# Routing gates in two instructions on two engines, two expert numbers loaded earlier, and new orders in attention

## The chip, the cores and the metric

The kernel runs on one core of a Trainium2 chip. Its engines are TensorE (PE in the rows; PEld are its weight loads), VectorE (DVE), ScalarE (ACT), GpSimd (POOL) and SyncE (SP). Each runs its own stream of instructions in order and waits on semaphores that others raise. The metric is the device time of one execution in microseconds (us). Rows come from one profiled execution; its span is the time from the first to the last instruction.

## The reference, cut to what matters

Four batches of 512 tokens of width 256. First cross-attention over 512 context rows, then a mixture of eight experts of which each token takes two.

```python
x = x + xattn(layernorm(x), ctx)        # q, k, v; softmax(q k^T / 16) v
n = layernorm(x)
probs = softmax(n @ Wr.T)               # 8 experts
top_v, top_i = top_k(probs, 2); top_v = top_v / sum(top_v)
for e in range(8):
    w_e = sum(where(top_i == e, top_v, 0))
    out += (gelu(n @ W1[e].T + b1[e]) @ W2[e].T + b2[e]) * w_e
x = x + out
```

## The kernel before, in words

**Two stages.** Attention goes batch by batch (b = 0 to 3), in four tiles of 128 queries (q). For each: `scores` (TensorE), `row_max` (VectorE), `soft` (ScalarE, exponentials), `turn_probs` (TensorE transposes), `take_turned` (ScalarE copies them to SBUF), `attend` (TensorE), `residual` (VectorE adds to x and takes the moments). Around that stand, per batch, the first normalization (`ln1_moments`, `ln1_apply` on VectorE, the root in `rsqrt(0, b)` on GpSimd), `values` and `queries`, the second normalization (`aggregate`, `rsqrt(1, b)`, `ln2_apply`), and the router: `turn_normal`, `logits` (TensorE), `route_choice` (twelve small operations of VectorE that find the two best experts), `second_exps`, `route_gates`, `ranks` (TensorE counts), `route_places`. Routed rows are written to a table in memory, `rows`, by expert: `rows_hi` (ScalarE) and `split_low` (GpSimd) turn a batch's normalized rows into two halves of 16 bits, `tokens` adds their numbers, and `send_rows(b, k)` scatters them from GpSimd, four indirect DMAs of 128 rows each for a batch's first (k = 0) or second choice.

Beside this, the experts' weights are prepared. Sixteen units (each 1 MB: the first or second matrix of an expert) are loaded in turn by SyncE into six places; `square` (ScalarE) sums their squares, `add_all` and `scale` make a power of two of it, `high` (ScalarE, two on GpSimd, one on VectorE) writes the high 16 bits, and `low(u)` (VectorE) the low ones. `LOW_ORDER` lists the units in the order of their `low`; a place is loaded anew when its `low` is done.

**The experts.** 39 tiles of 128 rows; tile t belongs to one expert whose number is read from the table `expert_of` into a register by each engine. The first nine tiles (`EARLY`) hold rows of batches 0 and 1 and start when `early_tables` is done and those rows are sent; the tables of the rest are made by `late_tables_1` to `_3` on VectorE between the tiles. On TensorE a tile has eight steps (t, m): `hidden` makes six products of the first layer, `second` three of the second layer for the tile before; the second layer lags ten steps, so `second` of tile 0 begins at step (1, 2). ScalarE takes `gelus`, two steps to a quarter; VectorE's `split` makes two 16-bit halves of them, half a tile at a time; `result` undoes the scales and adds the bias; ScalarE's `weigh(t - 2)` multiplies by the row's gate into one of four buffers y2; GpSimd's `scatter(t)` adds the rows to the output, one after another.

**Gates.** A row of `rows` carries three numbers behind its data: the first gate, the second, and its first choice. `mark(t)` on GpSimd compares the choice with the tile's expert (`rank_of`) and makes the gate by three instructions; `fresh` is zero for rows that a tile repeats from another.

**What sets the order.** It is written out by hand for each engine, as a list of calls; TensorE's loop in attention, and batch 3's `turn_normal`, `logits` and `ranks` among the expert tiles, are part of that.

## Time and profile before

| | us |
|---|---|
| median of 3 runs (lowest to highest) | 368.94 (368.29 to 372.85) |
| profiled execution, own time | 368.67 |
| its span | 366.9 |
| TensorE busy | 332.0 (90%) |
| ScalarE busy | 241.7 (66%) |
| VectorE busy | 225.6 (61%) |
| GpSimd busy | 214.1 (58%) |

Attention takes the span's first 128 us; the first expert product is at 130.86 us; the last product of TensorE ends at 353.5 us. The shares are means over stages with different limits: what an engine's saving is worth is read in the stretch where another engine waits for it.

### The profile page before, as it was taken

How to read it: one execution, taken by the hardware profiler on the slowest of the kernel's cores; microseconds unless marked ns; L12 is line 12 of the kernel's file. 1: busy time of each engine (PE TensorE's matmuls, PEld its weight loads, DVE VectorE, ACT ScalarE, POOL GpSimd, SP SyncE). 2: the span in 40 equal slices, each digit the busy share in tenths (PEclk: the TensorE clock that was granted, in tenths of full speed). 3: DMA queues.
4: the chain of work that ended last, by engine and by line, in shares of the span. 5: the costliest groups of instructions: out<-in, count | busy, mean ns of one | idle time of the engine just before them, and what ended most of it. 6: DMA issues, size and time to landing. Idle time of an engine off the chain costs nothing.

```text
span 366.9 us, 10330 instructions
## 1 busy us (share of the span) xinstructions
PE 332.0 (90%) x3428; PEld 285.3 (78%) x3428; DVE 225.6 (61%) x520; ACT 241.7 (66%) x493; POOL 214.1 (58%) x248
## 2 busy tenths in 40 slices
PE   7879999989899777898799999999999999999950
PEld 7637758757657577786699999999999999999940
DVE  3156789889789985584665555555465555555530
ACT  1569889999776645364667666766776676667620
POOL 5525905018858458857766666666557655665631
PEclk9999999999999989899999999999999999999995
DMA  7994566656802375322458443443344234422221
GB/s 251 361 364 140 216 238 222 222 169 193 283 32 87 60 197 108 89 51 84 102 74 83 52 59 48 60 59 39 56 59 59 34 59 59 50 29 30 32 29 14
DMA packets 51602, 40.85 MB, mean 111 GB/s; under 512 B 29248, under 2 KB 47296, under 8 KB 51424
## 3 DMA queue, kind: packets, MB, share of 16 engines
q1 hardware_dynamic: 41024, 26.97, 27.3%
q0 software_dynamic: 7584, 10.57, 16.8%
q10 hardware_dynamic: 2944, 2.66, 2.2%
q8 instruction: 30, 0.49, 0.5%
q14 instruction: 20, 0.16, 0.1%
HBM read 22.40 MB, written 12.66 MB: 96 GB/s over the span
## 4 chain that ended last, share of the span: by engine, by line
PE 58%; DMA 12%; DVE 11%; issue 6%; POOL 5%; ACT 3%; another core or an unknown queue 1%; SPq 1%; POOLq 1%; DVEq 0%; ACTq 0%
PE o_ps L791 20%; PE s_ps L774 12%; PE t_ps L774 11%; DMA out<-y,meta 8%; PE o_ps L657 4%; DMA x_sb<-x 4%; PE s_ps L638 3%; PE proj L604 2%; PE proj L625 2%; POOL rows L479 2%; DVE w2h L1097 2%; DVE w1l L1194 1%; ACT w2h L866 1%; PE t_ps L648 1%; DVE negmax L1134 1%
## 5 line engine op out<-in xcount | busy, mean ns | idle before, releaser
L515 POOL DMA_INDIRECT out<-y,meta x39 | 67.1, 1719 | 66.3 <-DMA out<-y,meta 32.7
L1464 DVE TENSOR_SCALAR gh<-g,up 128x512 f16<-128x512 f32 x78 | 39.2, 502 | 83.3 <-ACT g L1035 81.0
L1035 ACT ACTIVATE g<-s_ps,b_sb,down 128x128 f32<-128x128 f32 x156 | 62.7, 455 | 40.1 <-PE s_ps L774 39.7
L1035 ACT ACTIVATE g<-t_ps,b_sb,down 128x128 f32<-128x128 f32 x156 | 62.7, 454 | 36.8 <-PE t_ps L774 21.6
L791 PE MATMUL o_ps<-w2h,gh 128*128 x312 | 85.4, 274 | 1.1 <-issue 0.7
L791 PE MATMUL o_ps<-w2l,gh 128*128 x312 | 85.3, 274 | 0.6 <-issue 0.6
L791 PE MATMUL o_ps<-w2h,gl 128*128 x312 | 85.5, 274 | 0.3 <-issue 0.3
L774 PE MATMUL s_ps<-xs,w1h 128*128 128x128 f16 x624 | 62.1, 221 | 5.4 <-issue 5.1
L774 PE MATMUL t_ps<-xs,w1h 128*128 128x128 f16 x624 | 61.3, 222 | 0.0
L1466 DVE SCALAR_TENSOR_TENSOR gl<-g,up,gh 128x512 f16<-128x512 f32 x78 | 58.6, 751 | 2.8
L774 PEld LDWEIGHTS s_ps<-xs,w1h 128*128 x624 | 48.4, 99 | 10.1 <-issue 6.7
L774 PEld LDWEIGHTS t_ps<-xs,w1h 128*128 x624 | 48.7, 100 | 3.8
L479 POOL DMA_INDIRECT rows<-send,place x32 | 39.0, 1219 | 19.3 <-issue 8.9
L531 POOL TENSOR_SCALAR gates<-meta,rank_of,fresh 128x1 f32<-128x1 f32 x39 | 40.6, 1041 | 6.4 <-PE o_ps L657 5.0
L774 PE MATMUL s_ps<-xs,w1l 128*128 128x128 f16 x312 | 43.8, 221 | 0.4 <-issue 0.4
L774 PE MATMUL t_ps<-xs,w1l 128*128 128x128 f16 x312 | 43.4, 221 | 0.0
L791 PEld LDWEIGHTS o_ps<-w2h,gl 128*128 128x128 f16 x312 | 30.6, 98 | 4.7 <-issue 1.1
L791 PEld LDWEIGHTS o_ps<-w2h,gh 128*128 128x128 f16 x312 | 30.7, 98 | 2.6 <-issue 1.6
L657 PE MATMUL o_ps<-v_sb,probsT 128*128 128x256 f32 x128 | 30.6, 382 | 1.8 <-ACT probsT L853 1.8
L791 PEld LDWEIGHTS o_ps<-w2l,gh 128*128 128x128 f16 x312 | 30.6, 98 | 0.6 <-issue 0.5
L638 PE MATMUL s_ps<-ctx_sb,qT 128*128 128x512 f32 x64 | 29.8, 597 | 1.3 <-ACT qT L838 0.9
L657 PEld LDWEIGHTS o_ps<-v_sb,probsT 128*128 128x128 f32 x128 | 23.1, 190 | 5.0 <-ACT probsT L853 2.5
(191 smaller groups left out, 545.6 us busy)
## 6 DMA issues: line engine op xcount, KB each, us to landing
staged<-W1T SPq DMA_DIRECT2D x6, 1024.0 KB, 4.8
staged<-W2T SPq DMA_DIRECT2D x3, 1024.0 KB
w1h<-W2T SPq DMA_DIRECT2D x3, 1024.0 KB
x_sb<-x SPq DMA_DIRECT2D x4, 512.0 KB, 4.0
w1l<-W1T SPq DMA_DIRECT2D x2, 1024.0 KB, 11.7
w2l<-W2T SPq DMA_DIRECT2D x2, 1024.0 KB, 11.1
out<-x_sb ACTq DMA_DIRECT2D x4, 512.0 KB
rows<-send POOLq DMA_DIRECT2D x8, 130.0 KB, 6.4
```

Source lines behind the costliest of these rows:

```text
L479: pool.indirect_dma_start(out=rows, out_offset=bass.IndirectOffsetOnAxis(ap=place[:, b, k, q:q + 1], axis=0), in_=send[b % 2][:, q, :], in ...
L515: pool.indirect_dma_start(out=out, out_offset=bass.IndirectOffsetOnAxis(ap=meta[:, t % META, 3:4].bitcast(I32), axis=0), in_=y2[:, t % YR, ...
L531: nc.gpsimd.tensor_scalar(gates[:, v, 0:1], choice, rank, fresh[:, t:t + 1], ALU.is_equal, ALU.mult).then_inc(marked, 1)
L604: i = nc.tensor.matmul(bank[:, h * D:(h + 1) * D], ctx_sb[:, t, k * P:(k + 1) * P], wv_sb[:, t, :], start=(t == 0), stop=(t == 1))
L625: i = nc.tensor.matmul(bank[:, 0:LQ], fold[:, t, c * P:(c + 1) * P], normT[:, t, :], start=(t == 0), stop=(t == DC - 1))
L638: i = nc.tensor.matmul(s_ps[n % 2][:, 0:LK], qT[:, c, q * P:(q + 1) * P], ctx_sb[:, c, :], start=(c == 0), stop=(c == DC - 1))
L657: i = nc.tensor.matmul(o_ps[n % 2][:, 0:D], probsT[:, n % 2, k, :], v_sb[:, k, :], start=(k == 0), stop=(k == KT - 1))
L774: i = nc.tensor.matmul(h_ps[m // MQ][:, (m % MQ) * TR:(m % MQ + 1) * TR], first_weight(w, c, m, e), xs[:, t % XR, half, c, :], start=(k == ...
L791: i = nc.tensor.matmul(y_ps[t % 2][:, 0:D], l[:, t % 2, m, :], second_weight(w, m, e), start=(m == 0 and k == 0), stop=(m == MC - 1 and k ...
L1035: i = nc.scalar.activation(g[:, t % 2, m, :], h_ps[s][:, (m % MQ) * TR:(m % MQ + 1) * TR], ACT.Gelu, bias=b1_sb[:, bass.ds(e, 1), m:m + 1] ...
L1464: nc.vector.tensor_scalar(gh[:, u, m, :], g[:, u, m, :], by, None, ALU.mult).then_inc(g_high, 1)
L1466: nc.vector.scalar_tensor_tensor(out=gl[:, u, m, :], in0=g[:, u, m, :], scalar=by, in1=gh[:, u, m, :], op0=ALU.mult, op1=ALU.subtract).the ...
```

## The change

Seven things, all in one step. (1) `route_gates` sends the difference of the two gates with the row, by one operation more, so that `mark` needs two instructions; it has a place for each tile's gates and no longer waits for earlier tiles. (2) Tiles 0 to 8 are marked on GpSimd, 9 to 38 by `late_mark` on VectorE. (3) TensorE reads the first two experts' numbers ahead of `attend(3, 3)`. (4) `turn_normal`, `logits` and `ranks` of batch 3 move among the expert tiles. (5) The orders on ScalarE, VectorE and GpSimd in attention are new, with `LOW_ORDER` and SyncE's load of unit 15. (6) On GpSimd the last sends stand otherwise among the marks and the first three scatters. (7) The stores of batches 2 and 3 move to tiles 3 and 7.

```diff
-LOW_ORDER = (0, 1, 2, 5, 3, 4, 6, 7, 9, 8, 11, 10, 13, 12, 14, 15)
+LOW_ORDER = (0, 1, 3, 2, 5, 4, 6, 9, 7, 8, 10, 11, 13, 12, 14, 15)
...
             load_unit(13)
+            load_unit(15)
             load_ctx(3)
             load_unit(14)
-            load_unit(15)
...
+            def mark(t):
+
+                if t == 0:
+
+                    pool.wait_ge(o_full, NT)
+                pool.wait_ge(tables_ready, 1)
+                pool.wait_ge(meta_in[t % META], meta_landed(t))
+                more, second, choice = (meta[:, t % META, k:k + 1] for k in range(3))
+                nc.gpsimd.tensor_scalar(gates[:, t, 0:1], choice, rank_of[:, t:t + 1], more, ALU.is_equal,
+                                        ALU.mult).then_inc(marked, 1)
+                pool.wait_ge(marked, t * 2 + 1)
+                nc.gpsimd.tensor_scalar(gates[:, t, 1:2], gates[:, t, 0:1], second, None, ALU.add).then_inc(marked, 1)
...
             for t in range(TILES):
                 if t == EARLY:
                     pool.wait_ge(stored, 16 * B)
-                if t + 2 < TILES:
-                    mark(t + 2)
-                if t == 0:
-                    send_rows(2, 1)
-                if t == 1:
-                    tokens(3)
-                if t == 2:
-                    send_rows(3, 1)
                 scatter(t)
                 if t == 0:
                     second_exps(3)
+                    mark(5)
+                    send_rows(2, 1)
+                    send_rows(3, 0)
                 if t == 1:
-                    send_rows(3, 0)
+                    mark(6)
+                    send_rows(3, 1)
+                    mark(7)
+                    mark(8)
...
                 if not last:
                     turn_x(b + 1)
+                else:
+                    pe.wait_ge(tables_ready, 1)
+                    e_of = {0: expert(0), 1: expert(1)}
                 attend(b, 3)
...
             pe.wait_ge(low_ready, UNITS - 1)
-            e_of = {0: expert(0), 1: expert(1)}
...
-                if (t, m) == (2, 2):
+                if (t, m) == (1, 4):
                     turn_normal(B - 1)
-                if (t, m) == (2, 3):
+                if (t, m) == (2, 1):
                     logits(B - 1)
-                if (t, m) == (2, 7):
+                if (t, m) == (2, 4):
                     ranks(B - 1)
...
-                nc.vector.tensor_tensor(to[:, :, D + 1], second_exp[:], to[:, :, D], ALU.mult)
+                link(nc.vector.tensor_tensor(to[:, :, D + 1], second_exp[:], to[:, :, D], ALU.mult))
+                nc.vector.tensor_tensor(to[:, :, D], to[:, :, D], to[:, :, D + 1], ALU.subtract)
...
+            def late_mark(t):
+
+                if t < EARLY:
+                    return
+                n = (t - EARLY) * 2
+                dve.wait_ge(meta_in[t % META], meta_landed(t))
+                more, second, choice = (meta[:, t % META, k:k + 1] for k in range(3))
+                nc.vector.tensor_scalar(gates[:, t, 0:1], choice, rank_of[:, t:t + 1], more, ALU.is_equal,
+                                        ALU.mult).then_inc(late_marked, 1)
+                dve.wait_ge(late_marked, n + 1)
+                nc.vector.tensor_scalar(gates[:, t, 1:2], gates[:, t, 0:1], second, fresh[:, t:t + 1], ALU.add,
+                                        ALU.mult).then_inc(late_marked, 1)
...
             e_of = {0: expert(0)}
-            aggregate(1, 3, stats2_ready, ln2_var)
             dve.wait_ge(low_ready, lows_to(14))
             split(0, 0, e_of[0])
-            route_places(2)
+            ln2_apply(3)
```

Of the new orders three places follow, as the built programs have them.

**TensorE at the end of attention**, before and then now: L657 (now L651) is `attend`, L682 to L687 (now L676 to L681) are batch 2's `ranks`, the loads of `expert_of` read the two experts' numbers, L774 (now L769) is the first tile's `hidden`.

```order
L648 MATMUL t_ps<-ident,probs 128x128 x4
L657 MATMUL o_ps<-v_sb,probsT 128x256 x8
L682 MATMUL proj<-chosen,before 128x32
L684 MATMUL proj<-chosen,ones 128x24
L684 MATMUL proj<-chosen,ones 128x16
L684 MATMUL proj<-chosen,ones 128x8
L687 MATMUL proj<-chosen,ones 128x8 x4
L748 TENSOR_LOAD expert_of
L748 ISA x2
L748 TENSOR_LOAD expert_of
L748 ISA x2
L763 ISA x2
```

```order
L642 MATMUL t_ps<-ident,probs 128x128 x4
L651 MATMUL o_ps<-v_sb,probsT 128x256 x4
L698 TENSOR_LOAD expert_of
L698 ISA x2
L698 TENSOR_LOAD expert_of
L698 ISA x2
L651 MATMUL o_ps<-v_sb,probsT 128x256 x4
L676 MATMUL proj<-chosen,before 128x32
L678 MATMUL proj<-chosen,ones 128x24
L678 MATMUL proj<-chosen,ones 128x16
L678 MATMUL proj<-chosen,ones 128x8
L681 MATMUL proj<-chosen,ones 128x8 x4
```

The two loads now stand between the third and the fourth `attend` of batch 3, and the first expert product follows the ranks directly.

**VectorE around the choice of batch 2**, before and then now: from L1222 (now L1219) on it is the end of `route_choice(2)`; before it, behind the early tables, came the third row maximum, the low half of unit 12, a residual and the fourth row maximum. Now the choice begins right behind the third row maximum. L1194 (now L1191) is `low`, L1147 (now L1144) `residual`, L1134 (now L1131) `row_max`.

```order
L1222 TENSOR_TENSOR picked<-picked,rank 128x32
L1223 TENSOR_REDUCE second<-picked 128x4
L1224 TENSOR_TENSOR second_one<-rank,second 128x32
L1225 TENSOR_TENSOR chosen<-first_one,second_one 128x32
L1147 SCALAR_TENSOR_TENSOR x_sb<-o_ps,rowinv,x_sb 128x256
L1150 BN_STATS stats<-x_sb 128x6
L1194 SCALAR_TENSOR_TENSOR w1l<-staged,up,w1h 128x2048
```

```order
L1219 TENSOR_TENSOR picked<-picked,rank 128x32
L1220 TENSOR_REDUCE second<-picked 128x4
L1221 TENSOR_TENSOR second_one<-rank,second 128x32
L1222 TENSOR_TENSOR chosen<-first_one,second_one 128x32
L1191 SCALAR_TENSOR_TENSOR w1l<-staged,up,w1h 128x2048
L1131 TENSOR_REDUCE negmax<-s_ps 128x1
L1138 RECIPROCAL rowinv<-rowsum 128x1
L1144 SCALAR_TENSOR_TENSOR x_sb<-o_ps,rowinv,x_sb 128x256
```

The low half of unit 12 and the fourth row maximum moved behind the choice.

**GpSimd in batches 0 to 2**, before and then now: L444 and L446 (now L445 and L447) are `rsqrt`, L479 (now L493) `send_rows`, L470 (now L471) `split_low`, L463 (now L464) `tokens`. The first pair of each piece is `rsqrt(1, 1)`.

```order
L444 TENSOR_SCALAR vare<-mv 128x4
L446 TENSOR_TENSOR rstd<-vare,half 128x4
L479 DMA rows<-send,place 17408x260 x4
L463 IOTA send 128x4
L470 TENSOR_TENSOR send<-w2h,send 128x4x256
L444 TENSOR_SCALAR vare<-mv 128x4
L446 TENSOR_TENSOR rstd<-vare,half 128x4
L479 DMA rows<-send,place 17408x260 x4
```

```order
L445 TENSOR_SCALAR vare<-mv 128x4
L447 TENSOR_TENSOR rstd<-vare,half 128x4
L464 IOTA send 128x4
L471 TENSOR_TENSOR send<-w2h,send 128x4x256
L445 TENSOR_SCALAR vare<-mv 128x4
L447 TENSOR_TENSOR rstd<-vare,half 128x4
L493 DMA rows<-send,place 17408x260 x8
```

The first four sends of batch 0 moved behind `rsqrt(0, 3)`, the root for batch 3's first normalization.

## Rows read from the trace of the kernel before

**Rows 1.** Windows: busy us of each engine (instructions), then clock, DMA share, GB/s.

```profile
200.00:240.00 40.00, 40.00 (x545) 37.94 (x544) 21.74 (x39) 26.90 (x69) 26.95 (x34) 1.00 0.44 55
```

**Rows 2.** Chain of waits, near its end: start us, us, what.

```profile
353.91 3.89 DMA out<-y,meta
```

**Rows 3.** Timeline of TensorE: start us, us, instruction [idle before, and what ended it].

```profile
79.84 1.09 PE L612 MATMUL proj<-ident,w2h 128*128 128x128 f32 x8 [0.98 <-DVE w2h L1097]
...
96.07 1.09 PE L612 MATMUL proj<-ident,w2h 128*128 128x128 f32 x8 [1.49 <-DVE w2h L1097]
...
107.12 3.68 PE L638 MATMUL s_ps<-ctx_sb,qT 128*128 128x512 f32 x8
...
125.88 1.99 PE L657 MATMUL o_ps<-v_sb,probsT 128*128 128x256 f32 x8 [1.52 <-ACT probsT L853]
...
130.86 0.60 PE L774 MATMUL s_ps<-xs,w1h 128*128 128x128 f16 x4 [2.80 <-issue]
...
136.20 0.27 PE L791 MATMUL o_ps<-w2h,gh 128*128 x1
...
145.30 0.92 PE L671 MATMUL proj<-wr_sb,normT 128*128 128x8 f32 x7 [1.84 <-ACT normT L836]
...
147.08 0.27 PE L791 MATMUL o_ps<-w2h,gh 128*128 x1
...
151.90 0.27 PE L774 MATMUL s_ps<-xs,w1h 128*128 128x128 f16 x2
...
176.25 0.22 PE L774 MATMUL s_ps<-xs,w1h 128*128 128x128 f16 x1 [1.02 <-issue]
...
180.29 0.39 PE L774 MATMUL s_ps<-xs,w1h 128*128 128x128 f16 x4
```

**Rows 4.** Timeline of VectorE, from batch 3's first normalization to the first split.

```profile
94.56 1.46 DVE L1097 TENSOR_SCALAR w2h<-x_sb,mv,rstd 128x256 f32<-128x256 f32 x4 [1.63 <-POOL rstd L446]
...
108.26 1.38 DVE L1097 TENSOR_SCALAR w2h<-x_sb,mv,rstd 128x256 f32<-128x256 f32 x4
...
120.53 2.48 DVE L1209 TENSOR_TENSOR less_top<-lg,top 128x32 f32<-128x32 f32 x1
123.05 0.19 DVE L1210 SCALAR_TENSOR_TENSOR picked<-less_top,rank 128x32 f32<-128x32 f32 x1
...
133.45 0.38 DVE L1092 BATCH_NORM_AGGREGATE mv<-stats 128x2 f32<-128x6 f32 x4 [0.50 <-DVE stats L1150]
134.78 0.49 DVE L1464 TENSOR_SCALAR gh<-g,up 128x512 f16<-128x512 f32 x1 [0.95 <-ACT g L1035]
```

**Rows 5.** Timeline of GpSimd, sends and a split in attention.

```profile
87.12 2.52 POOL L479 DMA_INDIRECT rows<-send,place  x1 [0.30 <-issue]
...
109.13 1.14 POOL L479 DMA_INDIRECT rows<-send,place  x1 [1.70 <-DVE place L1256]
...
116.96 2.57 POOL L479 DMA_INDIRECT rows<-send,place  x1 [0.30 <-issue]
...
120.80 2.15 POOL L470 TENSOR_TENSOR send<-w2h,send 128x1024 f16<-128x1024 f32 x1
```

**Rows 6.** Windows with the lower granted clock; columns as in rows 1.

```profile
132.00:134.00 2.00, 2.00 (x21) 2.00 (x20) 1.29 (x7) 1.08 (x3) 1.18 (x4) 0.50 0.46 115
148.00:150.00 2.00, 2.00 (x18) 1.75 (x16) 1.69 (x10) 0.00 (x0) 1.39 (x3) 0.50 0.50 134
```

**Rows 7.** Chain of waits at the start of the experts.

```profile
128.37 2.49 issue
```

**Rows 8.** Groups by line and shape: count, busy us, mean ns, idle before.

```profile
L1194 DVE SCALAR_TENSOR_TENSOR w1l<-staged,up,w1h 128x2048 f16<-128x2048 f32 x6 | 14.1, 2343 | 0.0
```

**Rows 9.** Timeline of ScalarE, the high rows of batch 2.

```profile
118.61 1.05 ACT L888 ACTIVATE send<-w2h 128x1024 f16<-128x1024 f32 x1
```

**Rows 10.** Timeline of VectorE, start of the choice of batch 3.

```profile
147.49 0.19 DVE L1208 TENSOR_REDUCE top<-lg 128x4 f32<-128x32 f32 x1 [2.84 <-issue]
```

**Rows 11.** The page's groups of instructions: first instruction of a mark.

```profile
L531 POOL TENSOR_SCALAR gates<-meta,rank_of,fresh 128x1 f32<-128x1 f32 x39 | 40.6, 1041 | 6.4 <-PE o_ps L657 5.0
```

More of the change, by code:

```diff
@@ L171, in build @@
             [("probsT", [P, 2, KT, P])],
-            [("y1", [P, 2, D]), ("again", [P, TILES]), ("gates", [P, YR, 3]), ("rest", [P, 2 * D - TILES - 3 * YR])])
+            [("y1", [P, 2, D]), ("again", [P, TILES]), ("gates", [P, TILES, 2]), ("rest", [P, 2 * D - 3 * TILES])])
         wr_sb = sb("wr_sb", [P, DC, E])
@@ L504, in _ @@
             split_low(2)
+            mark(0)
+            mark(1)
+            tokens(2)
+            rsqrt(1, 3, ln2_var, ln2_rstd)
+            send_rows(2, 0)
+            mark(2)
+            mark(3)
+            split_low(3)
+            tokens(3)
+            mark(4)
             def scatter(t):
@@ L940, in _ @@
             square(2)
+            take_turned(0, 1)
             soft(0, 2)
-            take_turned(0, 1)
             square(3)
+            take_turned(0, 2)
             soft(0, 3)
-            take_turned(0, 2)
+            high(1)
+            take_turned(0, 3)
             square(4)
-            take_turned(0, 3)
-            high(1)
             turned_rows("xt", 1)
-            high(2)
+            square(5)
             take(("v", 1, 0), *value_tile(1, 0))
@@ L953, in _ @@
             take(("v", 1, 1), *value_tile(1, 1))
-            square(5)
+            high(2)
             queries(1)
@@ L1378, in _ @@
             low(1)
-            low(2)
+            low(3)
             scale(0, "end")
```

184 lines of the change are left out of this document (83 added, 101 removed).

## The prediction

> **What bounds the kernel now.** I read the windows first. From 200 to 240 us, and alike on to 320, TensorE is busy in every microsecond at the full clock: 545 products, 72 to a tile, in 40 us, which makes 5.3 us a tile and 0.66 us for each of its eight steps [rows 1]. The three engines beside it are half to two thirds busy, so no saving on them moves the end there. The last rows of the chain of waits are scatters of the last tiles, which start when TensorE has delivered [rows 2]. So the end is TensorE's end plus a tail of some 13.5 us (last product 353.5, span 366.9), and a change pays only where TensorE waits or runs slowly, before about 180 us.
>
> The TensorE timeline shows where [rows 3]. In attention it waits 0.98 us at 79.84 and 1.49 us at 96.07, both times for VectorE's normalized rows, then 1.52 us at 125.88 for the last transposed probabilities. The first expert product comes after 2.80 us of waiting at 130.86. The first output product of the experts, which needs tile 0's gelu split by VectorE, is at 136.20. The router's product of batch 3 waits 1.84 us at 145.30. Tile 3 begins at 151.90 and tile 7 at 180.29: 28.4 us for four tiles, where tiles otherwise take 21.2. So 7.2 us go there, mostly in "issue", a wait for nothing that the profile shows (1.02 us at 176.25 is the longest).
>
> VectorE sets the handover. It works from 94.56 to 134.78 nearly without a pause [rows 4]: what it waited for at 94.56 was GpSimd's root of batch 3, queued behind four sends of routed rows (one of them 2.52 us [rows 5]) and a split; and at 120.53 one subtraction of 128x32 took 2.48 us where its neighbours take 0.19, while GpSimd's split of batch 2's rows ran from 120.80 to 122.95 [rows 4, 5].
>
> TensorE's granted clock is at the lower level, 1.2 GHz, in two stretches, around 132 to 134 and 148 to 150 [rows 6], each behind a wait and thin work. A step of the experts takes 0.66 us at the full clock and twice that at the lower, and each stretch holds about 3.4 us of products at the lower: some 1.7 us lost in each.
>
> **The change part by part.** The two expert numbers: in the chain, 2.49 us of issue stand between VectorE's last low half for unit 14, at 128.37, and the first expert product [rows 7]. They move ahead of attention's last product, where TensorE waits 1.52 us for ScalarE anyway and where the sequencer can run ahead of the product before; I cost them at nothing there, at most 2.49 - 1.52 = 1.0 us, and gain up to 2.49 for TensorE's own start. But that start is not what counts next: the first output product needs VectorE's split.
>
> Attention up to batch 3. On GpSimd the root for batch 3's first normalization now stands ahead of the sends, and on VectorE the second normalization of batch 1 ahead of its places. The two waits of 0.98 and 1.49 us should go, 2.47 us. ScalarE now squares unit 15 before it takes batch 3's queries, so that TensorE waits some 0.7 us more for them than now. Net 1.75 us: batch 3's scores begin at 105.4 instead of 107.12 [rows 3] and the first row maximum can start at 107.25. Before, VectorE begins the same list of work, with the second normalization of batch 2, at 108.26 [rows 4], right behind batch 1's places. Gain 1.0 us.
>
> VectorE's list from there. By start-to-start times in its timeline: four row maxima at 0.62 (2.5), scaling 0.6, normalization 1.4, four reciprocals 0.4, the early tables 4.25, the choice 2.56, three low halves at 2.27, a little under their busy time as they overlap their neighbours [rows 8] (6.8), gates with one operation more 0.84, four residuals with moments at 0.86 (3.4), aggregation 0.3: 23.1 us, so 107.25 becomes 130.35 if nothing blocks it, against 133.75 now [rows 4].
>
> Does it get blocked? ScalarE needs 2.0 us from batch 3's third row maximum until it has sent batch 2's high rows (the exponentials, some 0.9, then the rows, 1.05 [rows 9]), and the split on GpSimd starts on that if the eight sends before it are through. Before, they ran from 109.13 to 120.80, with one of 2.57 us that met a low half of VectorE [rows 5]; without that 1.6 us they take 10.1 and, begun at 107.2, end at 117.3. VectorE's new order puts the choice of batch 2, some 2.6 us of small operations like the one that took 2.48, right behind that row maximum (115.5 to 118.15). So the split, ready at about 117.5, again falls into the choice, and I take the same block: 2.48 - 0.19 = 2.3 us less what is left of a gap, 2.1. At the other end, no block, it is 0. The Trainium skill, page "SBUF — State Buffer", section "Who interferes with whom", says that a VectorE instruction with two SBUF inputs and a GpSimd instruction that reads SBUF exclude each other for a whole instruction, whichever comes first. The 2.48 us here agrees; by that rule a split that comes after the choice would wait behind the low half instead, and VectorE would lose nothing.
>
> So the aggregation ends at 132.45. The places of batch 2 (0.97) now stand ahead of the first split; before, that room was a wait of 0.95 us for gelu [rows 4], so I count it fully against the change, with 0.5 for VectorE's own expert number. Split from 133.95 to 135.2: the first output product comes at 135.2 instead of 136.20, gain 1.0 us. TensorE, free earlier, will wait some 1.9 us there in place of the 2.80.
>
> Tiles 1 and 2. From 136.20 to tile 3 at 151.90 TensorE takes 15.7 us. The work in it: 13.5 steps of 0.66 (8.95), transposes 0.9, the router's product 1.75, ranks 0.25, together 11.85; the rest is 1.84 of waiting, 1.7 of lower clock and small gaps. The transposes now stand in step 4 of tile 1 and the router's product five steps later, so ScalarE's two copies fit between, and the 1.84 goes, the second slow stretch with it. The ranks move from step 7 to step 4 of tile 2, two steps (2.0 us with the halves) behind the router's product; but VectorE's choice began at 147.49 [rows 10], 0.4 us after that product's end at 147.08 [rows 3], and takes 2.56, and now tile 0's result comes ahead of it too (0.5). So a new wait of some 1.45 us at the ranks (0.4 + 0.5 + 2.56 - 2.0). 11.85 + 1.45 = 13.3: gain 2.4 us.
>
> Tiles 3 to 6. The three last groups of four sends move between the scatters of tiles 0, 1 and 2, closer together. The 7.2 us have no shown cause and I leave them. Bounds: gone (gain 7.2), or one output store more beside them, as the stores of batches 2 and 3 both fall here now (loss 1.7, the wait at 176.25 and its neighbour).
>
> The gates. 39 x 3 operations of GpSimd, the first of each averaging 1.04 us [rows 11], become 9 x 2, and 60 on VectorE at about 0.2 us. TensorE is the bound there; VectorE idles 83.3 us before its 78 casts. Nothing either way; if that cover were gone, 0.4 us a tile. The tail is the same.
>
> Sum, against the profiled execution's own 368.67 us (the median of the three runs is 368.94): 368.67 - 1.0 - 2.4 = **365.3 us**.
>
> **The rivals.** *VectorE is not blocked*: GpSimd's sends end later than 118.15, the low half takes the port first. All else the same, 365.3 - 2.1 = 363.2. For it: the sends may start late or meet the normalization; against it: the sum above.
>
> *The issue waits thin out*: they stand while sends and scatters are under way; with the sends done about 10 us earlier (they end near 165 instead of 174), half to all of 7.2 goes: 358 to 361.7.
>
> *The moves cancel*: the lower clock comes back behind the new waits (1.7) and the value loads cost 1.0 where they stand now: 368.
>
> *The sends block the scatters, slower than before*: GpSimd serves 12 sends and two scatters in its order ahead of tile 2's scatter, and ScalarE's weighing of tile 6 needs that scatter landed, as there are four output buffers. With 1.27 us a send, tile 2's scatter goes out at about 168 and lands near 173 (3.9 us [rows 2] and its issue); the weighing is due near 175 to 182. At the pace of the send at 87.12 (2.52 us and a gap of 0.30 [rows 5]) twelve sends would be 18 us longer; at 2.4 us each, 13: 4 to 11 us of waiting, so about 371. It decides from 1.5 us a send on. The sends in the expert tiles so far keep 1.3, which speaks against it.
>
> **How the numbers follow.** Forecast (365.3, itself 363 to 367) 0.45; not blocked 0.20; issue waits thin out 0.15; cancel 0.12; slower 0.08. The range takes in all but the outer parts: 358.5 to 369.5. Two per cent, 7.4 us, is about what a measurement of this kernel tells from no change: faster by more needs less than 361.6, the issue rival and the edge of the unblocked case, 0.20; slower by more needs 376.3, 0.02; the rest 0.78.
>
> **What would show it.** In the profile after: no wait of over a microsecond before the transposes of batches 1 and 3; the first output product near 135; one of VectorE's small choice operations of batch 2 at over 2 us (or none, if the rival holds); the router's product of batch 3 without a wait and the ranks with one of 1 to 2 us; the clock at full level around the ranks; four tiles from tile 3 on in some 28 us. It would be wrong if ScalarE, given more to do ahead of the last probabilities, became the late engine at attention's end, or if a load of unit 14 or 15, now in another order, came late for its square.

## The result and the profile after

The changed kernel takes 374.52 us (median of ten runs, 371.54 to 379.41), the kernel before 369.14 us in ten runs beside them; the ratio is 1.014, 95% interval [1.010, 1.019]. So it is slower by 5 us, where 365.3 us and a range up to 369.5 were forecast. The profiled execution, 379.38 us with a span of 377.4, is a slow one, and so are those of the pause, of the sends as before and of attention as before below, so that their timelines hold more time than the ratios tell. Of its excess 2.8 us arose in batch 0, where the x of batch 1 came 1.1 us later than in the profile before and the clock fell for 3.4 us. Neither is there in every profile: in the fourteen of this document that x comes at 18.8 to 22.2 us, and the fall of the clock near 27 us stands in five of the seven with the new attention orders and in one of the seven with the old. No run tests whether the new orders make it likelier, so up to some 2 us of the loss may lie there.

First TensorE's timeline, the lines that answer to [rows 3], in the same columns.

```profile
95.98 1.09 PE L606 MATMUL proj<-ident,w2h 128*128 128x128 f32 x8 [0.27 <-DVE w2h L1094]
107.63 3.68 PE L632 MATMUL s_ps<-ctx_sb,qT 128*128 128x512 f32 x8
...
115.31 1.85 PE L665 MATMUL proj<-wr_sb,normT 128*128 128x8 f32 x16
...
125.62 3.24 PE L651 MATMUL o_ps<-v_sb,probsT 128*128 128x256 f32 x8 [2.67 <-ACT probsT L846]
135.54 0.38 PE L769 MATMUL s_ps<-xs,w1h 128*128 128x128 f16 x4
142.18 0.27 PE L786 MATMUL o_ps<-w2h,gh 128*128 x1 [2.80 <-DVE gl L1466]
155.02 0.18 PE L676 MATMUL proj<-chosen,before 128*128 128x32 bf16 x1 [1.77 <-DVE chosen L1222]
159.01 0.63 PE L769 MATMUL s_ps<-xs,w1h 128*128 128x128 f16 x4
166.66 0.27 PE L769 MATMUL t_ps<-xs,w1l 128*128 128x128 f16 x2 [1.02 <-issue]
169.56 0.26 PE L769 MATMUL t_ps<-xs,w1h 128*128 128x128 f16 x1 [0.98 <-issue]
171.00 0.37 PE L769 MATMUL t_ps<-xs,w1l 128*128 128x128 f16 x2 [1.17 <-issue]
...
190.94 0.39 PE L769 MATMUL s_ps<-xs,w1h 128*128 128x128 f16 x4
```

The first output product (142.18, before 136.20) is 5.98 us later, 2.8 of them from batch 0; from there to tile 3 (159.01) it takes 16.83 us, before 15.70; from tile 3 to tile 7 (190.94) 31.93, before 28.39; from tile 7 to the end of the span 186.5, before 186.6. 5.98 + 1.13 + 3.54 - 0.1 is the 10.5 us between the two spans. Everything from tile 7 on is as before.

The lower clock tells the same: windows of the changed kernel, columns as in [rows 1].

```profile
126.00:133.00 7.00, 6.01 (x18) 4.45 (x17) 6.93 (x11) 3.97 (x7) 0.00 (x0) 0.51 0.11 20
143.00:146.00 3.00, 3.00 (x21) 2.78 (x19) 2.79 (x6) 1.93 (x4) 2.55 (x4) 0.55 0.74 188
157.00:160.00 3.00, 3.00 (x24) 2.57 (x22) 2.46 (x9) 1.27 (x4) 2.40 (x4) 0.50 0.39 44
167.00:177.00 10.00, 6.34 (x43) 4.49 (x41) 2.96 (x5) 3.51 (x9) 7.38 (x8) 0.51 0.46 134
```

Before, between 120 us and tile 7, there were two such stretches of 3.4 us [rows 6]; now there are four, 24 us together, each behind or among waits of TensorE.

The cause shows on ScalarE. Four lines of its timeline: the end of the second exponentials of batch 3, the logits of batch 2, and two gelus of tile 3.

```profile
116.83 0.22 ACT L838 ACTIVATION_READ_ACCUMULATOR probs<-s_ps,negmax 128x1 f32 x1
121.38 0.20 ACT L829 ACTIVATE lg<-proj 128x32 f32<-128x32 f32 x1 [4.33 <-remote]
...
168.23 0.46 ACT L1028 ACTIVATE g<-s_ps,b_sb,down 128x128 f32<-128x128 f32 x1 [6.37 <-remote]
172.67 1.50 ACT L1028 ACTIVATE g<-t_ps,b_sb,down 128x128 f32<-128x128 f32 x4 [3.24 <-PE t_ps L769]
```

ScalarE copies the logits 4.33 us after it is free, although by TensorE's line the router's product ended at 115.31 + 1.85 = 117.16. "Remote" means that the profile found nobody who released it. A product tells other engines that it is done by raising a semaphore, its signal; by the trace's record of semaphores this signal came only at 121.35. VectorE, whose choice needs the logits, stands still as long and then meets GpSimd's split:

```profile
121.61 0.19 DVE L1205 TENSOR_REDUCE top<-lg 128x4 f32<-128x32 f32 x1 [4.04 <-ACT lg L829]
...
123.40 2.04 DVE L1219 TENSOR_TENSOR picked<-picked,rank 128x32 f32<-128x32 f32 x1
```

What runs at the same time is GpSimd's sends. A row of sends means here that they follow each other with no more than the 0.30 us between them that every send has. Lines of two rows of eight in attention (the first begins at 93.04, the second runs from 109.88 to 119.96) and the first and the last of a row of eight among the expert tiles; the sends left out come every 1.27 us, but for the last three of the first row, which took 2.96, 2.80 and 2.25 us:

```profile
93.04 1.13 POOL L493 DMA_INDIRECT rows<-send,place  x1 [0.19 <-issue]
...
109.88 1.08 POOL L493 DMA_INDIRECT rows<-send,place  x1 [0.25 <-issue]
...
119.00 0.96 POOL L493 DMA_INDIRECT rows<-send,place  x1 [0.30 <-issue]
123.27 2.12 POOL L471 TENSOR_TENSOR send<-w2h,send 128x1024 f16<-128x1024 f32 x1 [3.32 <-ACT send L881]
...
159.22 1.10 POOL L493 DMA_INDIRECT rows<-send,place  x1 [0.51 <-issue]
...
168.37 0.96 POOL L493 DMA_INDIRECT rows<-send,place  x1 [0.30 <-issue]
```

For every product of TensorE that raises a semaphore, its end can be set against the record of the signal. The profile models the ends of products, but away from GpSimd's DMAs the two agree: in the kernel before, of more than 100 signals that fall outside GpSimd's indirect DMAs (sends and scatters) and the 2 us behind each, none is later than 0.014 us. Of those in or close behind a row of sends many are late, by up to 3.7 us; in the changed kernel by up to 9.1:

```
kernel    sends on GpSimd             product ends   signal    late
before    row of 8, batch 1           115.52         118.50    2.98
before    row of 4, batch 2           141.00         143.88    2.89
before    row of 4, batch 3           164.53         167.90    3.36
before    row of 4, batch 3           172.75         176.41    3.66
after     row of 8, batch 1           117.16         121.35    4.19
after     row of 8, batches 2 and 3   162.15         168.10    5.95
after     the same row                163.47         172.54    9.07
```

That is theory A: **while GpSimd sends without a gap, TensorE's signals are held, and longer in longer rows**. Two rivals went with it: B, the new orders of ScalarE and VectorE lengthen attention without any held signal, and C, the loss comes from the other moves among the expert tiles, above all batch 3's router products and ranks.

### The profile page after: what moved, and what is told of

It is laid out like the page before. It is cut to its first block, busy times and chain, and to the rows that moved or that the text cites. A ratio compares the mean times of both kernels' runs of the same rounds, so it can differ in the third digit from the quotient of the medians.

```text
span 377.4 us, 10264 instructions
## 1 busy us (share of the span) xinstructions
PE 340.1 (90%) x3428; PEld 290.3 (77%) x3428; DVE 239.2 (63%) x584; ACT 241.6 (64%) x493; POOL 158.2 (42%) x149
## 4 chain that ended last, share of the span: by engine, by line
PE 48%; DMA 7%; issue 6%; DVE 5%; ACT 3%; another core or an unknown queue 1%; POOLq 1%; DVEq 0%; ACTq 0%
PE o_ps L786 23%; PE t_ps L769 12%; PE s_ps L769 12%; DMA out<-y,meta 7%; PE proj L606 1%; DVE picked L1219 1%; ACT w1h L869 1%; ACT w1l L859 1%; ACT g L1028 0%; DVE x_sb L1144 0%; PE s_ps L632 0%; POOLq L109 0%; DVE w1l L1191 0%; PE proj L665 0%
## 5 line engine op out<-in xcount | busy, mean ns | idle before, releaser
L539 POOL DMA_INDIRECT out<-y,meta x39 | 64.5, 1654 | 135.3 <-ACT y L1043 65.7
L786 PE MATMUL o_ps<-w2h,gh 128*128 x312 | 86.3, 276 | 3.5 <-DVE gl L1466 2.8
L786 PE MATMUL o_ps<-w2l,gh 128*128 x312 | 86.2, 276 | 0.5 <-issue 0.5
L1028 ACT ACTIVATE g<-t_ps,b_sb,down 128x128 f32<-128x128 f32 x156 | 62.6, 453 | 29.8 <-PE t_ps L769 25.8
L769 PE MATMUL t_ps<-xs,w1h 128*128 128x128 f16 x624 | 61.2, 221 | 2.3 <-issue 2.3
L769 PE MATMUL s_ps<-xs,w1h 128*128 128x128 f16 x624 | 61.3, 222 | 0.0
L769 PEld LDWEIGHTS t_ps<-xs,w1h 128*128 x624 | 48.1, 99 | 7.3 <-issue 3.7
L769 PEld LDWEIGHTS s_ps<-xs,w1h 128*128 x624 | 48.7, 100 | 4.0
L769 PE MATMUL t_ps<-xs,w1l 128*128 128x128 f16 x312 | 43.5, 222 | 2.2 <-issue 2.2
L769 PE MATMUL s_ps<-xs,w1l 128*128 128x128 f16 x312 | 43.6, 222 | 0.0
L493 POOL DMA_INDIRECT rows<-send,place x32 | 36.9, 1153 | 9.9 <-issue 9.9
L651 PE MATMUL o_ps<-v_sb,probsT 128*128 128x256 f32 x128 | 32.6, 402 | 2.7 <-ACT probsT L846 2.7
L632 PE MATMUL s_ps<-ctx_sb,qT 128*128 128x512 f32 x64 | 31.3, 623 | 1.3 <-ACT qT L831 0.9
L651 PEld LDWEIGHTS o_ps<-v_sb,probsT 128*128 128x128 f32 x128 | 24.7, 203 | 6.0 <-ACT probsT L846 2.9
L769 PEld LDWEIGHTS t_ps<-xs,w1l 128*128 x312 | 24.3, 99 | 2.4 <-issue 2.4
```

What stands on the lines that cost most here:

```text
L493: pool.indirect_dma_start(out=rows, out_offset=bass.IndirectOffsetOnAxis(ap=place[:, b, k, q:q + 1], axis=0), in_=send[b % 2][:, q, :], in ...
L539: pool.indirect_dma_start(out=out, out_offset=bass.IndirectOffsetOnAxis(ap=meta[:, t % META, 3:4].bitcast(I32), axis=0), in_=y2[:, t % YR, ...
L632: i = nc.tensor.matmul(s_ps[n % 2][:, 0:LK], qT[:, c, q * P:(q + 1) * P], ctx_sb[:, c, :], start=(c == 0), stop=(c == DC - 1))
L651: i = nc.tensor.matmul(o_ps[n % 2][:, 0:D], probsT[:, n % 2, k, :], v_sb[:, k, :], start=(k == 0), stop=(k == KT - 1))
L769: i = nc.tensor.matmul(h_ps[m // MQ][:, (m % MQ) * TR:(m % MQ + 1) * TR], first_weight(w, c, m, e), xs[:, t % XR, half, c, :], start=(k == ...
L786: i = nc.tensor.matmul(y_ps[t % 2][:, 0:D], l[:, t % 2, m, :], second_weight(w, m, e), start=(m == 0 and k == 0), stop=(m == MC - 1 and k ...
```

## The experiments

All ratios are to the kernel before on the same chip. Most lines of the changed orders stay; only the edit is shown.

**A pause.**

```diff
             send_rows(1, 0)
+            pool.wait_ge(proj_full, uses["logits", 2, 0] + 1)
             send_rows(1, 1)
```

> The changed kernel, with one wait more on GpSimd: the last four sends of batch 1 wait until TensorE's router product of batch 2 has signalled. Nothing is left out. Theory A (signals held): in the changed kernel TensorE's signals come late while GpSimd's sends run without a gap (router product ends at 117.16, its signal at 121.35, as the last of sixteen sends lands). With a pause the signal should come within 0.5 us of the product's end, ScalarE's wait of 4.33 us before the logits should go, attention's end come 3 to 4 us earlier, the ratio to the kernel before fall from 1.014 to about 1.005. Theory B (orders of ScalarE and VectorE alone make attention longer, no held signal): the wait stays where it is and everything behind the sends (the split, the handover) comes later: 1.014 or up to 1.02. Theory C (the loss is in the expert tiles): attention may move, the ratio stays over 1.01.

Measured: 1.002 [0.998, 1.006]. GpSimd's timeline around the pause, TensorE's router product and ScalarE's logits:

```profile
116.70 0.96 POOL L493 DMA_INDIRECT rows<-send,place  x1 [0.30 <-issue]
120.19 0.96 POOL L493 DMA_INDIRECT rows<-send,place  x1 [2.53 <-PE proj L666]
```

```profile
118.06 1.85 PE L666 MATMUL proj<-wr_sb,normT 128*128 128x8 f32 x16
```

```profile
119.95 0.20 ACT L830 ACTIVATE lg<-proj 128x32 f32<-128x32 f32 x1
```

With sends standing still, the product's end at 119.91 is signalled at 119.92 and the logits are copied at 119.95. From batch 3's first scores to the first output product it takes 29.3 us, in the changed kernel 34.6 (142.18 - 107.63), before 29.1. An added wait that delays the last sends made the kernel faster by some 1.2%, each ratio uncertain by some 0.4: A, and against B, by which it would have become slower, and C, which said over 1.01.

**Sends as before among the expert tiles.**

```diff
                 if t == 0:
                     second_exps(3)
                     mark(5)
                     send_rows(2, 1)
-                    send_rows(3, 0)
                 if t == 1:
                     mark(6)
-                    send_rows(3, 1)
+                    send_rows(3, 0)
                     mark(7)
                     mark(8)
+                if t == 2:
+                    send_rows(3, 1)
```

> The changed kernel, with GpSimd's last two groups of four sends behind the scatters of tiles 1 and 2 instead of 0 and 1, so that no eight sends stand in a row among the expert tiles. Nothing is left out. Theory A (signals held by long rows of sends): TensorE's issue waits between 160 and 172 us, 5.8 us in the changed kernel, fall to about 3, part of the stretch at the lower clock goes, 2 to 4 us less: ratio about 1.005. Theory B (attention's orders): no change, 1.014. Theory C (other moves among the expert tiles: ranks earlier, stores at tiles 3 and 7): no change, 1.014, and the issue waits stay as they are.

Measured: 1.006 [1.001, 1.010]. The first output product to tile 8 takes 51.1 us in place of 54.0, the latest signal in the tiles is 4.3 us late in place of 9.1. As A said.

**Cover for the late signal.**

```diff
-            take_logits(2)
             soft(3, 2)
+            take_logits(2)
...
-            route_choice(2)
             low(12)
             row_max(3, 3)
             invert(3, 2)
             residual(3, 0)
+            route_choice(2)
```

> The changed kernel, with ScalarE's logits of batch 2 behind the third exponentials again and VectorE's choice of batch 2 behind the low half, the fourth row maximum and the first residual again, as before the change. Nothing is left out. Theory A: the signal is still held, but only the choice waits for it; the exponentials, the low half and the row maximum run meanwhile. Attention's end 2 to 3 us earlier, ratio about 1.007. Theory B: the same gain, but without any late signal of TensorE in the trace (the product's signal within 0.5 us of its end). Theory C: ratio over 1.01.

Measured: 1.014 [1.007, 1.020], from four runs: no gain in time, where A said about 1.007; by the time alone this run fits C. Its profile, of the shortest of the four (372.65 us, median 376.06), still shows the late signal, against B. In it attention is shorter (27.9 us became 22.1 from batch 3's first scores, here at 104.0, to the first expert product at 126.13; the wait for the logits is down to 0.96 us), but what follows is as slow as in the changed kernel, 54.5 us from the first output product to tile 8, with signals up to 8.7 us late in the row of eight there and 20 us at the lower clock. One thing is worth a look: VectorE's low half now lies beside the sends, and one of them is slow.

```profile
112.83 0.96 POOL L493 DMA_INDIRECT rows<-send,place  x1 [0.30 <-issue]
114.09 2.92 POOL L493 DMA_INDIRECT rows<-send,place  x1 [0.30 <-issue]
117.31 0.96 POOL L493 DMA_INDIRECT rows<-send,place  x1 [0.30 <-issue]
```

The router's signal, due at 113.50, came at 115.60, inside that slow send and not at the row's end. Before the change it is the same: the slow send of 116.96 [rows 5], and the signal at 118.50. No run changed this alone, so that a slow send lets the signals out is read from these coincidences.

**Attention's orders as before.**

```diff
-LOW_ORDER = (0, 1, 3, 2, 5, 4, 6, 9, 7, 8, 10, 11, 13, 12, 14, 15)
+LOW_ORDER = (0, 1, 2, 5, 3, 4, 6, 7, 9, 8, 11, 10, 13, 12, 14, 15)
...
```

What is left out puts the lists of ScalarE, VectorE and GpSimd and the load of unit 15 back in the same way.

> The changed kernel with every order in attention as before the change (ScalarE, VectorE, GpSimd, the order of the low halves and of the loads); the gates in two instructions on two engines, the early loads of two expert numbers and all moves among the expert tiles stay. Nothing is left out. Theories A and B: the loss made in attention goes, what eight sends in a row cost in tiles 2 and 3 stays: ratio 1.000 to 1.007. Theory C (all of the loss is behind attention): 1.012 to 1.016.

Measured: 1.003 [0.997, 1.008], as A and B said and against C alone. The first output product comes 28.3 us behind batch 3's first scores; from there to tile 8 it takes 56.3 us, the rows of eight among the tiles being still there.

**Sends spaced out, in the changed kernel and in the one before.** Each send waits for another quarter of a tile on TensorE. In the changed kernel, with the pause:

```diff
-            send_rows(2, 0)
+            send_rows(2, 0, quarters=(5, 6, 7, 8))
...
             mark(4)
+            send_rows(2, 1, (0, 1), (10, 11, 13, 14))
...
                     mark(5)
-                    send_rows(2, 1)
-                    send_rows(3, 0)
+                    send_rows(2, 1, (2, 3), (10, 11, 13, 14))
                 if t == 1:
                     mark(6)
-                    send_rows(3, 1)
+                    send_rows(3, 0, quarters=(16, 17, 18, 19))
+                if t == 2:
+                    send_rows(3, 1, quarters=(21, 22, 23, 24))
...
                 for q in qs:
+                    if quarters:
+                        pool.wait_ge(h_full, quarters[q])
```

> The changed kernel with the pause of the first experiment and with its last sixteen sends spaced out: each waits for a further quarter of a tile on TensorE, and the scatters of tiles 0, 1 and 2 stand between groups of at most four. Nothing is left out. Theory A (TensorE's signals are held while GpSimd sends without a gap): signals late by at most about 1 us, TensorE's issue waits between tile 1 and tile 8 (5 to 7 us in both kernels) nearly gone, eight tiles from the first output product in some 45 us instead of 49 (before) and 54 (after): 361 to 365 where the kernel before has 369, ratio 0.98 to 0.99. Rival (the issue waits have another cause: the code's own fetches, the loads of rows, the scatters): ratio 1.000 to 1.005 as in the first experiment, and the issue waits stay.

> The kernel before, with its last sixteen sends spaced out in the same way and nothing else changed. Nothing is left out. Theory A: its 7.2 us of issue waits in tiles 3 to 6 were signals held by four rows of four sends; two thirds of them go, and a stretch at the lower clock perhaps: ratio 0.98 to 0.99. Rival (another cause): 1.000, or up to 1.01 if the later sends make tile 9 wait for its rows.

Measured: 0.996 [0.993, 1.000] and 0.993 [0.989, 0.997]. Both less than expected: in the changed kernel only the sends of batch 2 came apart, in the one before only the second four of it; the others reached their turn late, with the quarters that they wait for long over, and ran in twos and fours. But it tells what a gap is worth. In the changed kernel, around single sends (139.01, 140.59), signals are 0.27 and 0.61 us late, in the remaining row of four up to 4.5. In the kernel before, with no other change, the first output product to tile 8 went from 49.4 to 46.5 us, though signals in its remaining rows are still up to 4.0 us late: a part of its issue waits went with the rows.

**The gates alone**, put into the kernel before (the new `mark` and `late_mark`, as in the change):

```diff
-                if t + 2 < TILES:
+                if t + 2 < EARLY:
                     mark(t + 2)
...
                     split(t + 1, 0, e_of[t + 1])
+                    late_mark(t + 1)
```

> The kernel before with the gates alone: route_gates sends the difference, mark has two instructions, nine marks on GpSimd where they stood and thirty on VectorE. Nothing is left out. By the prediction and by theory A: no change, 0.998 to 1.002, since neither engine is the bound from tile 9 on. Rival: VectorE's sixty new operations delay the halves of the gelu and TensorE waits for them, up to 0.4 us a tile: up to 1.03.

Measured: 1.006 [1.002, 1.010], a little slower, where no change was expected. Its profiled execution, 368.94 us where the median is 370.94, does not show where: tile 8 begins at 185.4 us and the span is 367.1, before 185.6 and 366.9. The rival's 0.4 us a tile is out; what the half per cent is stays open.

**What is left without new orders and new rows of sends**, the edits of the second and the fourth experiment together.

```diff
-LOW_ORDER = (0, 1, 3, 2, 5, 4, 6, 9, 7, 8, 10, 11, 13, 12, 14, 15)
+LOW_ORDER = (0, 1, 2, 5, 3, 4, 6, 7, 9, 8, 11, 10, 13, 12, 14, 15)
...
-                    send_rows(3, 1)
+                    send_rows(3, 0)
```

> The changed kernel with attention's orders as before the change and the last two groups of sends behind the scatters of tiles 1 and 2, as in the second and fourth experiment together. What is left of the change: gates, early loads of two numbers, the router's products of batch 3 moved, the stores at tiles 3 and 7. Nothing is left out. Theory A: all that lengthened the rows of sends is undone, and the moved router's products bring what the prediction says: 0.992 to 1.000. Theory C (the moves among the expert tiles cost by themselves): 1.005 to 1.01.

Measured: 1.004 [1.001, 1.007], slower than A with the prediction's gain for the router's products said (up to 1.000) and just under what C said. Those products bring no gain that shows: where the wait ahead of them went, the one of 1.77 us ahead of the ranks came. This, the half per cent of the gates, the early loads or the moved stores is what stays of theory C, together at most 0.7%; loads and stores had no run of their own.

**Longer rows in the kernel before.**

```diff
             send_rows(2, 0)
+            send_rows(2, 1)
             split_low(3)
...
-                if t == 0:
-                    send_rows(2, 1)
...
-                if t == 2:
-                    send_rows(3, 1)
...
                     send_rows(3, 0)
+                    send_rows(3, 1)
```

> The kernel before with longer rows of sends and nothing else: the second four of batch 2 directly behind the first four, and the second four of batch 3 directly behind its first four, in place of four rows of four. Nothing is left out. Theory A (a longer row holds TensorE's signals longer): signals up to 5 to 7 us late inside the rows, issue waits and slow clock grow, ratio 1.005 to 1.015. Rival (what was lost behind attention came from the moved router products, the stores or the gates): 0.998 to 1.002.

Measured: 1.019 [1.012, 1.026], more than A said. The kernel before, with nothing changed but that rows of four follow each other in pairs, is as slow as the changed kernel or slower. ScalarE waits 6.54 us for a transpose whose signal is held, and TensorE itself stops, in "issue":

```profile
149.09 1.08 ACT L834 ACTIVATE normT<-proj 128x512 f32<-128x512 f32 x2 [6.54 <-remote]
```

```profile
143.66 0.27 PE L789 MATMUL o_ps<-w2h,gh 128*128 x1 [1.27 <-issue]
...
148.09 0.37 PE L772 MATMUL s_ps<-xs,w1h 128*128 128x128 f16 x2 [1.82 <-issue]
```

```profile
136.82 1.27 POOL L479 DMA_INDIRECT rows<-send,place  x1 [0.82 <-POOL send L463]
...
146.00 0.96 POOL L479 DMA_INDIRECT rows<-send,place  x1 [0.30 <-issue]
```

The first eight sends run from 136.82 to 146.96; the signal that the gelu waits for, due at 139.91, came at 148.90, 9.0 us late (5 to 7 were expected). From the first output product to tile 8 it takes 60.0 us in place of 49.4, with 20 us at the lower clock.

**The ranks late again.**

```diff
-                if (t, m) == (2, 4):
+                if (t, m) == (2, 7):
                     ranks(B - 1)
...
-                if t == 1:
-                    route_places(3)
                 if t + 1 < TILES:
                     split(t + 1, 0, e_of[t + 1])
                     late_mark(t + 1)
                 if t == 1:
+                    route_places(3)
                     late_tables_1()
```

> The changed kernel with TensorE's ranks of batch 3 back in step 7 of tile 2, and VectorE's places of batch 3 behind the first split of tile 2 again. Nothing is left out. The wait of 1.77 us ahead of the ranks, which stands in every run with the ranks in step 4, goes. By theory A that is worth 1.8 us and perhaps part of a stretch at the lower clock, up to 3.4; the held signals stay: ratio 1.005 to 1.010. Theory C (the moved router products are the larger part of the loss): 1.000 or less.

Measured: 1.011 [1.004, 1.018].

```profile
154.69 0.18 PE L676 MATMUL proj<-chosen,before 128*128 128x32 bf16 x1
```

The wait is gone from the trace, the time hardly differs from the changed kernel's 1.014: just above A's range, and not C. Signals are held as in the changed kernel, 4.2 us in attention and up to 8.9 among the tiles.

**Better spaced**, in both kernels. The changed one has the ranks late and the pause; the one before has the pause.

```diff
+            send_rows(2, 0, quarters=(4, 5, 6, 7))
...
+            send_rows(2, 1, (0, 1), (8, 9, 11, 12))
...
+            send_rows(2, 1, (2, 3), (8, 9, 11, 12))
...
+                    send_rows(3, 0, quarters=(16, 18, 19, 21))
...
+                    send_rows(3, 1, quarters=(22, 24, 25, 27))
```

> The changed kernel with the pause, with its last sixteen sends one to three quarters of a tile apart, never more than two without a gap, and with the ranks of batch 3 in step 7 of tile 2. Nothing is left out. Theory A: no signal over 2.5 us late, no wait at the ranks, tile 3 and tile 8 some 3 us earlier than in the fifth experiment: ratio 0.985 to 0.992, about 364 where the kernel before has 368.9. Rival: as the fifth experiment, 0.996.

> The kernel before with the pause ahead of the last four sends of batch 1 and its last sixteen sends spaced, those of batch 3 wider than in the sixth experiment. Nothing is left out. Theory A: the router product's signal of batch 2, 3.0 us late before, comes at once, ScalarE's wait of 1.27 us goes; signals in the expert tiles at most about 2.5 us late: ratio 0.985 to 0.992. Rival (the pause makes the sends, the split and the handover later, and nothing is won): 0.993 to 1.000.

Measured: **0.985 [0.978, 0.991]**, 364.62 us where the kernel before has 369.22: faster than both; and 0.990 [0.986, 0.994]. TensorE's waits of the first, from the first output product until tile 7:

```profile
136.79 0.27 PE L791 MATMUL o_ps<-w2h,gh 128*128 x1 [1.07 <-issue]
150.43 0.18 PE L681 MATMUL proj<-chosen,before 128*128 128x32 bf16 x1 [2.22 <-DVE chosen L1227]
```

The ranks still wait, against the expectation; behind them the longest wait is 0.88 us of issue. Its sends of batch 3 ("..." leaves out a scatter at 167.59, without a gap):

```profile
161.50 1.23 POOL L495 DMA_INDIRECT rows<-send,place  x1 [0.54 <-issue]
163.03 0.98 POOL L495 DMA_INDIRECT rows<-send,place  x1 [0.30 <-issue]
164.31 1.11 POOL L495 DMA_INDIRECT rows<-send,place  x1 [0.30 <-issue]
166.20 1.09 POOL L495 DMA_INDIRECT rows<-send,place  x1 [0.77 <-PE s_ps L774]
...
169.51 0.99 POOL L495 DMA_INDIRECT rows<-send,place  x1 [0.30 <-issue]
170.80 0.97 POOL L495 DMA_INDIRECT rows<-send,place  x1 [0.31 <-issue]
172.66 0.97 POOL L495 DMA_INDIRECT rows<-send,place  x1 [0.90 <-PE s_ps L774]
174.47 1.23 POOL L495 DMA_INDIRECT rows<-send,place  x1 [0.84 <-PE t_ps L774]
```

Gaps of 0.8 to 0.9 us, between three, four (with the scatter), one and one, were enough here: no signal among the tiles is more than 1.8 us late, none in the whole trace more than 2.2. In the other kernel, the one before with the pause, the router's signal came at once, as expected; but the last four sends still ran in one row with a scatter behind them (175.25 to 182.39), and signals there are up to 4.3 us late, where at most 2.5 were expected. TensorE in three windows of 20 us, first the changed kernel better spaced, then as it was given:

```profile
120.00:140.00 20.00, 16.68 (x148) 13.76 (x147) 17.79 (x40) 12.43 (x23) 10.97 (x13) 0.91 0.52 120
140.00:160.00 20.00, 17.78 (x221) 16.51 (x219) 14.81 (x43) 10.39 (x27) 15.82 (x19) 0.91 0.45 102
160.00:180.00 20.00, 18.25 (x235) 15.89 (x232) 13.96 (x35) 11.64 (x30) 14.13 (x16) 1.00 0.35 95
```

```profile
120.00:140.00 20.00, 14.64 (x109) 11.24 (x107) 16.77 (x41) 12.77 (x24) 5.26 (x9) 0.83 0.24 73
140.00:160.00 20.00, 15.72 (x160) 14.41 (x161) 13.15 (x41) 8.50 (x20) 13.09 (x17) 0.84 0.52 76
160.00:180.00 20.00, 14.20 (x135) 11.22 (x134) 6.21 (x16) 6.13 (x16) 15.24 (x19) 0.74 0.45 121
```

Between 160 and 180 us TensorE gets 235 products through in place of 135, at the full clock.

All fourteen kernels side by side, by TensorE's timelines (us; one execution each, so the columns need not add up to the ratio, which is of medians):

```
                         scores(3,0) to     first output    ratio
                         first output       to tile 8
before                   29.1               49.4            1
after                    34.6               54.0            1.014
pause                    29.3               52.8            1.002
sends as before          34.5               51.1            1.006
cover                    31.1               54.5            1.014
attention as before      28.3               56.3            1.003
changed, spaced          29.3               51.4            0.996
before, spaced           29.1               46.5            0.993
gates alone              29.1               49.1            1.006
attention, sends before  28.1               52.3            1.004
before, rows of eight    28.1               60.0            1.019
ranks late               34.6               51.4            1.011
changed, better spaced   29.2               45.1            0.985
before, better spaced    28.2               49.1            0.990
```

The first column is about 34.5 wherever the changed orders meet an unbroken row of sends, 31 with the cover, and 28 to 29 otherwise. The second follows the rows of sends among the tiles, less cleanly. How the 5 us divide between the two places the ratios don't settle: 1.2% by the pause, 0.9% by the sends, each uncertain by half a per cent.

## Why the prediction was wrong

**Attention up to batch 3.** Right: the wait before the transposes of batch 3 fell from 1.49 to 0.27 us, that of batch 1 to none. Batch 3's scores began at 104.0 and 104.8 us in the two profiles of the new orders that batch 0 did not delay (cover; changed, spaced), forecast 105.4.

**VectorE's list, and "ScalarE needs 2.0 us from batch 3's third row maximum until it has sent batch 2's high rows".** Here the prediction failed first. The new order puts the logits ahead of the third exponentials, I saw no wait in that, and took the signal of the router's product as there when the product ends. From the third row maximum (done at 117.49) to the high rows (122.13 + 1.06) it took 5.7 us, 4.33 of them the wait for a held signal. VectorE stood still 4.04 us, and the block by the split, priced at 2.1 us, was there as well: 2.04 - 0.19. The exclusion of two such instructions that the Trainium skill states (page "SBUF — State Buffer", section "Who interferes with whom") agrees with the trace again: the split ran from 123.27 to 125.39, the slow operation from 123.40 to 125.44. So the first output product came at 142.18 and not at 135.2; 2.8 us of that are batch 0's, the rest is this step. From batch 3's first scores to the first output product the forecast was 135.2 - 105.4 = 29.8 us; it took 34.6, and with the pause, which lets the signal out, 29.3. The clue stood in the trace before:

```profile
118.52 0.20 ACT L836 ACTIVATE lg<-proj 128x32 f32<-128x32 f32 x1 [1.27 <-remote]
```

ScalarE took the logits of batch 2 there 3.0 us behind the router's product, after 1.27 us of waiting for which the profile names nobody. There the exponentials came first and covered the rest.

And one gain in this step worked the other way round. I counted it as good that the eight sends would no longer meet a low half of VectorE. In the trace before, the signal came out during that slow send.

**Value loads.** Nothing contradicts the cost of nothing: the first expert product follows the ranks at once (135.54).

**Tiles 1 and 2, gain 2.4.** Right was the mechanism, a new wait at the ranks, 1.77 us for 1.45. Wrong was the clock: the one stretch at the lower clock there was to go, and two stand there now; the 13.3 us became 16.8. (The sum of 13.3 also left out some 0.3 us of small gaps.) The wait at the ranks is one reason, but without it (ranks late) the time hardly falls.

**"Tiles 3 to 6: the 7.2 us have no shown cause and I leave them."** The term that was mis-sized: 7.2 us became 10.7 (31.93 - 21.2), and I had bounded the loss by 1.7. Issue waits there grew from 4.6 to 5.8 us, and 10 us now run at the lower clock, before none. The cause could have been found in the same trace: the issue waits of 152.8 to 154.2, 167.1 to 167.9 and 174.0 to 177.9 us stand at the ends of three of the four rows of sends among the tiles or close behind them; the change put two rows together.

**The gates**, forecast nothing: 1.002 to 1.010 alone, so perhaps 2 us, unexplained. **The tail** is the same.

**The rivals.** The slower one named the right instructions (sends) and the right side with another mechanism, a scatter that comes too late; the sends among the tiles kept their 1.27 us, so its condition was not met. "Issue waits thin out" had the right cause in its first half, that they stand while sends are under way, and the wrong conclusion: not when the sends end counts, but whether there are gaps in them.

## What to carry to other kernels

A wait that ends by "remote", or in "issue", is a question: compare the producer's end with the consumer's start, and the record of semaphores between them, before a term of the sum rests on either. Do not put indirect DMAs of GpSimd in long rows beside work of TensorE that others wait for: in this kernel gaps of some 0.9 us after one to four of them, with a pause of 2.5 us in attention and the ranks late, took some 10 us off the changed kernel, and a wait put into the issuing queue is a cheap way to get them. When an order is set anew, look at what stands behind each wait that was covered so far.

## What the runs showed of the hardware

Signals of TensorE's products are late by more than 0.8 us only in and close behind rows of GpSimd's indirect DMAs, in each of the fourteen traces: among the expert tiles up to 4.7 us in rows of four (6.1 in the kernel with the pause, where one row of four follows another after 1.27 us), up to 6.9 to 9.1 in rows of eight. Behind single DMAs, sends or scatters, it is at most 0.8 us. Elsewhere, in the kernel before, the changed one and the one with rows of eight, more than 300 signals came within 0.015 us. Products themselves went on in attention: the transposes, `attend` and scores behind the router's product ran on while their signals were held, and all four signals came within 0.21 us, 121.35 to 121.56. In the expert tiles TensorE then stopped too. The Trainium skill, page "TensorE: Matmul & The Clock Gate", section "The cost: per-tile semaphore tail", says that the increments of a matmul cut into tiles serialize, and puts each at some 26 ns. The four held signals came out 60 to 90 ns apart, so a queue of that size does not make the microseconds inside a row; there the measurement decides. The first two rows of four in the kernel before, at 83 to 102 us, held nothing; in each a send was slow (2.52 us at 87.12 [rows 5], 3.02 at 97.52). What in a row of sends holds the signals, the descriptors that GpSimd writes or the transfers they start, no run here tells apart.
